# Moving a head pair's output projection between the gate and value projections of a later pair

**Trace summary.** One profiled execution on the slowest core, in us unless ns is written; L12 is line 12 of the kernel. 1 busy time (PEld: TensorE's weight loads), 2 busy tenths in 40 slices (PEclk: granted clock), 3 DMA queues, 4 the chain that ended last, 5 costly groups with the idle time before them and its releaser, 6 DMA issues. The chain is left out here.

```text
span 1830.5 us, 49164 instructions
## 1 busy us (share of the span) xinstructions
PE 1631.1 (89%) x18603; PEld 1176.2 (64%) x18604; DVE 1007.6 (55%) x2575; ACT 358.2 (20%) x771; POOL 850.7 (46%) x982
## 2 busy tenths in 40 slices
PE   3999999999999999999999999999981989888886
PEld 2777776766767776767767676777660555555454
DVE  4656565655656565656556565656554233333387
ACT  1111111111111111111111111111110344444211
POOL 3435444545445454545444454544442344444455
PEclk9999999999999999999999999999995999999998
DMA  4000000000000000000000000000002222222243
GB/s 167 2 19 8 26 11 23 11 22 14 22 18 18 26 8 25 11 22 11 22 14 21 20 17 25 8 25 11 22 10 82 58 63 63 62 64 62 96 157 137
DMA packets 58001, 68.71 MB, mean 38 GB/s; under 512 B 10176, under 2 KB 42306, under 8 KB 57568
## 3 DMA queue, kind: packets, MB, share of 16 engines
q1 hardware_dynamic: 49344, 48.79, 8.5%
q0 software_dynamic: 8480, 17.13, 2.9%
HBM read 37.74 MB, written 28.66 MB: 36 GB/s over the span
## 5 line engine op out<-in xcount | busy, mean ns | idle before, releaser
L450 POOL TENSOR_TENSOR qd<-q_sb,q_decay 128x512 f32<-128x512 f32 (+3 forms) x516 | 430.8, 865 | 606.6 <-ACT q_sb L398 593.3
L398 ACT ACTIVATE q_sb<-ps_qg,bq_sb 128x512 f32<-128x512 f32 x129 | 88.7, 687 | 852.6 <-PE ps_qg L239 852.6
L265 PE MATMUL ps_a<-qd,kd 64*32 64x32 f32 (+3 forms) x8192 | 215.9, 240 | 1.7 <-issue 1.6
L995 POOL DMA_INDIRECT y_dram<-ye,xs x136 | 133.6, 982 | 179.0 <-DVE ye L984 159.9
L265 PEld LDWEIGHTS ps_a<-qd,kd 64*32 64x32 f32 x8192 | 198.7, 111 | 27.3 <-issue 26.1
L745 DVE TENSOR_TENSOR att<-ps_a,mask 128x512 int32<-128x512 int32 x256 | 164.6, 685 | 93.7 <-PE ps_a L265 93.7
L248 PEld LDWEIGHTS ps_kv<-wv_sb,xnT 128*128 128x128 f32 x1032 | 126.9, 193 | 122.4 <-DVE kd L573 122.4
L755 DVE SCALAR_TENSOR_TENSOR state<-state,pw,ps_s 64x256 f32<-64x256 f32 x256 | 122.8, 480 | 121.9 <-PE ps_s L283 120.0
L585 DVE TENSOR_TENSOR v_sb<-ps_kv,bv_sb 128x512 f32<-128x512 f32 x129 | 89.2, 692 | 163.7 <-PE ps_kv L248 163.7
L248 PE MATMUL ps_kv<-wv_sb,xnT 128*128 128x128 f32 x1032 | 148.3, 287 | 31.0 <-DVE kd L573 29.2
L500 POOL DMA_INDIRECT xs_dram<-erows,slot x128 | 127.3, 995 | 70.7 <-DVE erows L676 37.6
(11 more groups left out here) (173 smaller groups left out, 2154.5 us busy)
## 6 DMA issues: line engine op xcount, KB each, us to landing
xs<-xs_dram SPq DMA_DIRECT2D x144, 66.0 KB, 1.8
state<-y_dram SPq DMA_DIRECT2D x16, 512.0 KB, 3.6
x_in<-x SPq DMA_DIRECT2D x17, 256.0 KB, 2.7
x_res<-x SPq DMA_DIRECT2D x16, 256.0 KB, 2.7
x_dram<-erows SPq DMA_DIRECT2D x16, 256.0 KB, 2.5
kbar<-x_dram SPq DMA_DIRECT2D x16, 256.0 KB, 3.8
out<-v_sb SPq DMA_DIRECT2D x16, 256.0 KB, 2.0
xs_dram<-pad SPq DMA_DIRECT2D x39, 66.0 KB, 1.8
```

The costliest lines, as they stand in the source:

```text
L265: last = pe.matmul(ps_a[h][keys, b, BL * a:P], kd[rows, u, b, keys], qd[a][rows, u, b, :], start=True, stop=True, skip_group_check=True)
L450: last = pool.tensor_tensor(qd[a][:, u], q_sb[:, u, :, BL * a:P], decay, ALU.mult)
L995: pool.indirect_dma_start(out=y_dram, out_offset=bass.IndirectOffsetOnAxis(xs[:, v, P:P + 1].bitcast(U32), 0), in_=ye[:, v, :], in_offset= ...
```

**Timings so far.**

| what | before |
|---|---|
| median of 3 runs | 1829.28 us (1827.04 to 1829.62) |
| the profiled execution, its own time | 1832.31 us |
| its span in the trace | 1830.5 us |
| TensorE busy, whole span | 1631.1 us (89%) |
| TensorE, mean of 100 us stretches from 400 to 1300 us | 94.74 us busy |
| VectorE, same stretches | 59.92 us busy |
| GpSimd, same stretches | 48.44 us busy |
| ScalarE, same stretches | 15.87 us busy |

**Reference program.**

```python
xn = _layer_norm(x, ln_gamma, ln_beta)
Q, K, V = xn @ WQ.T + bQ, xn @ WK.T + bK, xn @ WV.T + bV    # 16 heads each
gate = silu(xn @ Wg.T + bg)
alpha = sigmoid(alpha_logit)
def step(h, qkv):                       # scan over the rows, h: 64 x 64 per head
    q, k, v = qkv
    h = alpha[None, :, :, None] * h + k[:, :, :, None] * v[:, :, None, :]
    return (h, einsum('bhi,bhij->bhj', q, h))
o = scan(step) * gate
y = o.reshape(batch, seq_len, D_INNER) @ WO.T + bO
x = _layernorm(x + (residual + y))
# then: the experts, and a second layer norm
```

**Patch.** At pairs 1 to 6 `project_o` of pair p - 1 is no longer issued behind `outputs` of pair p, but earlier in the same turn of the loop, between the gate and the value projections of pair p + 1. Pairs 0 and 7 keep their order. No work is added or taken away.

```diff
-            def project_kgv(n, p):
+            def project_kgv(n, p, before_v=lambda: None):
                 pe.wait_ge(v_done, n)
                 pe.matmul(flat(ps_kv), wk_sb[:, p, :], flat(xnT), start=True, stop=True).then_inc(k_ready, 1)
                 pe.wait_ge(q_done, n + 1)
                 pe.matmul(ps_qg[:], wg_sb[:, p, :], flat(xnT), start=True, stop=True).then_inc(g_ready, 1)
+                before_v()
                 pe.wait_ge(kd_done, n + 1)
...
                     if p < NP - 1:
                         project_q(n + 1, p + 1)
-                        project_kgv(n + 1, p + 1)
+                        if p > 0:
+                            project_kgv(n + 1, p + 1, before_v=lambda: project_o(g, n - 1, p - 1, 1 - u))
+                        else:
+                            project_kgv(n + 1, p + 1)
...
                         outputs(n, p, u, half)
-                        if p > 0:
-                            project_o(g, n - 1, p - 1, 1 - u)
                         continue
```

**Estimate beforehand.** TensorE was taken to bound the kernel; 6.4 us from shorter handovers and perhaps one from a smoother handover gave 1829.3 - 7 = 1822 us, 8 times in 10 between 1811 and 1829.

**Effect.** The kernel now needs 1.6% more time.

The changed kernel takes 1860.43 us (median of 4 runs, 1859.69 to 1865.96), the kernel before 1829.45 us beside it: a ratio of 1.0165, 95% interval 1.0147 to 1.0183. It is 31 us slower.

The account below looks back on a forecast made before the run.

Parts of the forecast that it names:

- TensorE's wait in turn 5 would not be filled: Before pair 5's value projection: idle time stays, as the normalise awaits GpSimd's root; filling it would have given about 1808 us.
- the chain is therefore as long as it was: From pair 4's to pair 5's value projection: exactly one output projection before and after the change, so the length stays.
- nothing is added: Moved output projections: og of pair p - 1 is done long before and the same matmuls run, so no extra time.
- the handover from gate to value projection, 0.96 us, would fall to 0.86 us in four turns: At pairs 1, 2, 3 and 6 the output projection covers a 0.10 us wait for kd: 6.4 us over 16 groups.
- slower would come from an output projection still running when kd is ready: Value projection and all behind it 0.3 us later in two pairs per group: 10 us, 1839 us; slower given 0.08.

**Why the prediction was wrong.**

Turn p is the loop's turn for head pair p. kd is k times its decay, made by VectorE; qd is q times its decay, made by GpSimd; the root is GpSimd's reciprocal root, which VectorE's normalise of the next group's rows needs.

The prediction was 1822 us, 7 us faster; measured were 1860.43 us, 31 us slower. The main cause: with the output projection of pair 3 gone from behind the outputs of turn 4, the q projection of turn 5 comes some 0.9 us earlier, and GpSimd's qd starts 0.05 us ahead of VectorE's normalise instead of 0.59 us behind its start. VectorE's four passes are then each held up by one of GpSimd's multiplies: 3.35 us instead of 2.06 us, on the path to kd and so to the value projection. With GpSimd made to wait for the normalise, and everything else of the change kept, the normalise took 1.11 us and the kernel 1814.13 us, where the kernel before took 1831.31 us beside it.

- **That TensorE's wait in turn 5 would not be filled, because GpSimd's root for the normalise does not come earlier.** Right: the normalise starts 8.24 us behind turn 4's value projection, 8.31 us before the change.
- **That the chain is therefore as long as it was.** This step failed. It took the normalise's 2.06 us as a fixed length. Of the four passes three had taken 0.85 us together, and the fourth 1.29 us, because GpSimd's multiply had begun 0.18 us before it. A duration that holds a contention was carried to a place where the other engine starts at another time. The trace of the kernel before showed both lengths: in its last group, where qd came 0.04 us ahead, the normalise took 3.34 us. The distance from turn 4's to turn 5's value projection went from 11.08 to 12.30 us in 13 of 15 groups instead of staying.
- **That nothing is added.** The same matmuls run, but q_sb, the projected q that qd is made from, comes 0.93 us earlier against the root, and that is what let GpSimd in first. That it is turn 4's move was shown from both sides: with that move alone the kernel took 1871.18 us, with all the other moves and not this one 1828.53 us, where the kernel before took 1831.31 us.
- **That the handover from gate to value projection, 0.96 us, would fall to 0.86 us in four turns.** This step failed too: ready work did not shorten the handover. The gate projection hands over to the output projection after 0.96 us as well (855.82 to 856.78), though that one's operand had been done since 853.40 us. A gain of near that size came by luck, from handovers behind it: in turn 2 the output projection passed on after 0.89 us instead of 0.99, and the value projection after 0.89 instead of 0.96. The stretches from turn 1 to turn 4 gave back 0.31 us in a group, and 15 x 0.31 = 4.6 us, where 6.4 us was forecast. With GpSimd's qd waiting in both kernels, the moves again left the group shorter, by 0.31 us (82.28 against 82.59 us). The two times, 1814.13 and 1818.98 us, are not clearly apart: the runs range from 1812.12 to 1816.27 and from 1810.87 to 1823.91 us.
- **That slower would come from an output projection still running when kd is ready.** It did not: in turn 5 the output projection ended at 857.83 and kd at 860.13 us, in turn 4 at 847.71 and 847.83 us.
- **TensorE's clock** was in no step. After turn 5's idle time of 2.35 us the granted clock of the stretch up to turn 6's value projection was 0.84 in 5 of 15 groups, and that stretch took 10.92 to 10.98 us instead of 9.34; with GpSimd waiting it was 1.00 in all 15.

Of the 27.3 us by which the first 15 groups grew in the trace, turns 4 to 5 are 15.5 us, turns 5 to 6 5.9 us and the stretch from turn 7 to the next turn 0 10.5 us, less the 4.6 us. The first two are shown to be the contention and what follows it. Of the third, GpSimd's wait took back 0.22 of the 0.70 us in a group. The rest stays open. This stretch holds the start of the loop's next round, and its length goes with a granted clock of 0.70 to 1.00: the clock was below 0.75 in 9 of the 15 groups after the change and in 3 before it. Why that comes more often with the output projections moved was not tested, and each kernel has one trace.

VectorE's passes of 128x128 take 0.34 us each when GpSimd is still, and as long as GpSimd's instruction beside it (1.30 and 1.03 us beside multiplies of 1.26 and 0.99) when it is not. The Trainium skill, "SBUF — State Buffer", section "SBUF: two separate sides", says that VectorE and GpSimd share a pair of SBUF ports as an exclusive lock: against a VectorE instruction in a two-port mode or with two inputs in SBUF, whoever starts first holds the pair for the whole instruction while the other is fully blocked. The trace agrees: each of the four passes ended 0.08 to 0.09 us behind the end of the multiply that had started ahead of it. In "VectorE: DVE Perf Modes", section "Mode 2×_2P — use both read ports for one tensor", the Trainium skill has a `tensor_scalar` in fp32 between SBUF tensors as one that uses both read ports, and PSUM operands as shut out of it. The normalise's passes are of the first kind, and kd reads PSUM. The trace fits: after the change kd took 0.75 us in turn 2 (from 826.45 us), wholly beside GpSimd's qd (826.35 to 829.68), and 0.74 us in turn 5 (from 859.39), when qd had just ended. kd is another operation as well, so that PSUM is the reason is not shown by itself.

**What to carry to other kernels.**

Before a step on the critical path is taken over at its old length, look at its instructions one by one: passes of one shape with very different times (0.34 and 1.29 us here) can mean that something else runs beside them, and the change may move that. Look at every group too: the last one here already showed the 3.34 us. An engine with slack that starts earlier need not be harmless. Where VectorE has a few short passes on the path and GpSimd long instructions off it, as here, it is worth trying to let GpSimd wait: two lines were worth 0.9% in the kernel before.

**What the runs showed of the hardware that was not expected.**

Four passes of VectorE in a row met four multiplies of GpSimd in a row, and the two took strict turns: each pass lasted about as long as the multiply beside it, 3.35 us for the four in place of 1.11, although GpSimd lost almost nothing (3.31 us for the four, 3.33 without a pass beside them). When the passes came first, three went through in 0.85 us and GpSimd's first multiply took 1.38 us instead of 1.26. So 0.6 us in the order of two starts decided between one pass held up and all four.
